# A single-head attention layer: one Q-K weight product, four item banks, and a new order of the batch's items

## The diff under test

The scores are computed from one product of the query and key weights, made once: scores = (A h + a) . h + a term per query row, with A = Wk^T Wq. So the right side of the score matmuls is h itself, and there are no key items. `h_part` becomes a pair, one for each parity of the batch. A term of the key bias that depends on the query row alone shifts the row maximum; it is made by 16 one-column matmuls (`row_terms`) in the second GroupNorm item, and it turns the one small VectorE operation after the row maximum into two, the second waiting for the first. The ring of item banks goes from two to four. The queries move to steps three and four, the GroupNorm items stand alone in step five, and the first output half moves to steps six and seven.

```diff
     ((("v", 0), ("v", 1)), (("v", 2), ("v", 3))),
     ((("out_before", 0),), ()),
     ((("out_before", 1),), ()),
-    ((("k", 0), ("k", 1)), (("k", 2), ("k", 3))),
     ((("q", 0), ("q", 1)), ()),
-    ((("out", 0),), (("gn", 0), ("gn", 1))),
+    ((("q", 2),), (("q", 3),)),
+    ((), (("gn", 0), ("gn", 1))),
+    ((("out", 0),), ()),
     ((("out", 1),), ()),
-    ((("q", 2), ("q", 3)), ()),
 )
...
-FIRST_ITEMS = CB + 4 * CB
+FIRST_ITEMS = CB + 2 * CB
+ITEM_BANKS = 4
...
-        h_part = [sb(f"hs_part{i}", [P, CB, N], F16) for i in range(2)]
+        h_parts = [[sb(f"hs_part{e}{i}", [P, CB, N], F16) for i in range(2)] for e in range(2)]
...
-        item_ps = ctx.enter_context(nc.psum_tensor("item_ps", [P, 2, HALF], F32))
+        item_ps = ctx.enter_context(nc.psum_tensor("item_ps", [P, ITEM_BANKS, HALF], F32))
...
+            def row_terms(e, out):
+
+                for i in range(BLOCKS):
+                    for k in range(CB):
+                        last = nc.tensor.matmul(out[:, i:i + 1], h_parts[e][0][:, k, i * P:(i + 1) * P],
+                                                row_weight[:, k:k + 1], start=(k == 0), stop=(k == CB - 1),
+                                                skip_group_check=True)
+                return last
...
+                    if e is not None and j == CB - 1:
+                        last = row_terms(e, out[:, 12:12 + BLOCKS])
...
                     for qx, kx in ((0, 0), (0, 1), (1, 0)):
                         for half in range(IH):
                             last = nc.tensor.matmul(s_ps[i % 2][:, half, :], q_part[e][qx][:, k, at],
-                                                    k_part[e][kx][:, k, half * HALF:(half + 1) * HALF],
+                                                    h_parts[e][kx][:, k, half * HALF:(half + 1) * HALF],
...
+            for m in range(CB):
+                for k in range(CB):
+                    last = nc.tensor.matmul(s_ps[1][:, 0, m * C:(m + 1) * C], w_full[:, k, WQ + m * P:WQ + (m + 1) * P],
+                                            w_full[:, k, WK:WK + C], start=(k == 0), stop=(k == CB - 1))
+            last.then_inc(wqk_made, 1)
...
-            for x, item in enumerate([("k", j) for j in range(4)] + [("q", j) for j in range(4)]):
-                emit_item(0, 0, item, x % 2, CB + x + 1)
+            pe.wait_ge(wqk_high, 3)
             pe.wait_ge(h_split, CB)
+            row_terms(0, s_ps[1][:, 1, 32:32 + BLOCKS]).then_inc(row_made, 1)
+            for x, item in enumerate([("q", j) for j in range(4)]):
+                emit_item(0, 0, item, (CB + x) % ITEM_BANKS, CB + x + 1)
...
-                    dve.wait_ge(max_link, done)
-                    nc.vector.tensor_scalar(neg_max[:, at], row_max[:, at], -ATT_SCALE, None,
-                                            ALU.mult).then_inc(max_made, 1)
+                    dve.wait_ge(max_link, 2 * done - 1)
+                    if i == 0:
+                        dve.wait_ge(term_made, n + 1)
+                    term = row_term[e][:, i:i + 1]
+                    nc.vector.tensor_scalar(true_max[:, at], row_max[:, at], term, ATT_SCALE, ALU.add,
+                                            ALU.mult).then_inc(max_link, 1)
+                    dve.wait_ge(max_link, 2 * done)
+                    nc.vector.scalar_tensor_tensor(out=neg_max[:, at], in0=term, scalar=ATT_SCALE, in1=true_max[:, at],
+                                                   op0=ALU.mult, op1=ALU.subtract).then_inc(max_made, 1)
```

More of the change, by code:

```diff
@@ L1038 @@
 LAST_ITEMS = len(LAST_ORDER)
-SPLIT_ITEMS = [item for item in ITEM_ORDER if item[0] in "vkq"]
-FIRST_ITEMS = CB + 4 * CB
-assert ITEMS % 2 == 0 and LAST_ITEMS % 2 == 0 and FIRST_ITEMS % 2 == 0
+SPLIT_ITEMS = [item for item in ITEM_ORDER if item[0] in "vq"]
+FIRST_ITEMS = CB + 2 * CB
+ITEM_BANKS = 4
+assert 2 * ITEMS % ITEM_BANKS == 0
 def is_last_batch(n):
@@ L1072, in single_head_layer @@
         w_full = t["shared"]
-        wqk_part = [sb(f"wqk_part{i}", [P, CB, 2 * C], F16) for i in range(2)]
+        wqk_part = [sb(f"wqk_part{i}", [P, CB, C], F16) for i in range(2)]
+        q_bias = sb("q_bias", [P, CB], F32)
+        row_weight = sb("row_weight", [P, CB], F16)
+        bias_product = sb("bias_product", [P, CB], F32)
+        row_bias = sb("row_bias", [P, 1], F32)
+        s_ones = sb("s_ones", [P, P], F32)
+        row_term = [sb(f"row_term{i}", [P, BLOCKS], F32) for i in range(2)]
+        true_max = sb("true_max", [P, 2], F32)
         wov_part = [sb(f"wov_part{i}", [P, CB, C], F16) for i in range(2)]
         bias = sb("o_bias", [P, CB], F32)
-        h_part = [sb(f"hs_part{i}", [P, CB, N], F16) for i in range(2)]
+        h_parts = [[sb(f"hs_part{e}{i}", [P, CB, N], F16) for i in range(2)] for e in range(2)]
         h_full = sb("hs_full", [P, CB, N], F32)
         q_part = [[sb(f"qs{e}{i}", [P, CB, N], F16) for i in range(2)] for e in range(2)]
-        k_part = [[sb(f"ks{e}{i}", [P, CB, N], F16) for i in range(2)] for e in range(2)]
         v_part = [[sb(f"vs{e}{i}", [P, JB, C], F16) for i in range(2)] for e in range(2)]
@@ L1097, in single_head_layer @@
         s_ps = [ctx.enter_context(nc.psum_tensor(f"s_ps{i}", [P, IH, HALF], F32)) for i in range(2)]
-        item_ps = ctx.enter_context(nc.psum_tensor("item_ps", [P, 2, HALF], F32))
-        w_copied = sem("s_w_copied")
+        item_ps = ctx.enter_context(nc.psum_tensor("item_ps", [P, ITEM_BANKS, HALF], F32))
         w_split = sem("s_w_split")
+        wqk_made = sem("wqk_made")
+        wqk_high = sem("wqk_high")
+        product_made = sem("product_made")
+        row_made = sem("row_made")
+        term_made = sem("term_made")
         wov_made = sem("wov_made")
@@ L1130, in single_head_layer, with item_bank_of @@
         END = (B - 1) * ITEMS + LAST_ITEMS + FIRST_ITEMS
+        def item_bank_of(n, e, item):
+            return (FIRST_ITEMS + e * ITEMS + item_place(n, item)) % ITEM_BANKS
         def split_count(n, item):
-            return n * len(SPLIT_ITEMS) + (4 * CB + SPLIT_ITEMS.index(item) + 1)
+            return n * len(SPLIT_ITEMS) + (2 * CB + SPLIT_ITEMS.index(item) + 1)
         def step_count(n, i):
@@ L1167, in _, with split_h @@
         def _(pool):
-            def split_h(n, k):
+            def split_h(n, e, k):
                 pool.wait_ge(h_made, n * CB + (k + 1))
-                nc.gpsimd.tensor_tensor(h_part[1][:, k, :], h_full[:, k, :], h_part[0][:, k, :],
+                nc.gpsimd.tensor_tensor(h_parts[e][1][:, k, :], h_full[:, k, :], h_parts[e][0][:, k, :],
                                         ALU.subtract).then_inc(h_split, 1)
             for k in range(CB):
-                split_h(0, k)
+                split_h(0, 0, k)
             for j in range(2):
@@ L1184, in batch @@
                     if i in (1, 2) and not is_last_batch(n):
-                        split_h(n + 1, i - 1)
+                        split_h(n + 1, 1 - e, i - 1)
                     pool.wait_ge(prob_high, step_count(n, i))
@@ L1211, in high_part @@
                     half, m = j // CB, j % CB
-                    part, b = (q_part, BQ) if what == "q" else (k_part, BK)
-                    nc.scalar.activation(part[e][0][:, m, half * HALF:(half + 1) * HALF], ps, ACT.Identity,
-                                         bias=vec[:, layer, b, m:m + 1]).then_inc(item_high, 1)
+                    nc.scalar.activation(q_part[e][0][:, m, half * HALF:(half + 1) * HALF], ps, ACT.Identity,
+                                         bias=q_bias[:, m:m + 1]).then_inc(item_high, 1)
             def step_items(n, e, items):
                 for item in items:
-                    if item[0] in "vkq":
-                        high_part(n, e if item[0] == "v" else 1 - e, item, item_place(n, item) % 2,
+                    if item[0] in "vq":
+                        high_part(n, e if item[0] == "v" else 1 - e, item, item_bank_of(n, e, item),
                                   item_count(n, item), split_count(n, item))
@@ L1223, in _ @@
                 nc.scalar.activation(credit[:, 4 + i:5 + i], gmat[:, 0:1], ACT.Exp).then_inc(exp_done, 1)
-            for x, item in enumerate([("k", j) for j in range(4)] + [("q", j) for j in range(4)]):
-                high_part(0, 0, item, x % 2, CB + x + 1, x + 1)
+            act.wait_ge(wqk_high, 3)
+            for x, item in enumerate([("q", j) for j in range(4)]):
+                high_part(0, 0, item, (CB + x) % ITEM_BANKS, CB + x + 1, x + 1)
             act.wait_ge(zero_made, 4)
@@ L1258, in item_bank @@
                 return item_ps[:, bank, :]
+            def row_terms(e, out):
[5 more added lines that the diff above has]
+                return last
             def emit_item(n, e, item, bank, count):
                 what, j = item
+                h_part = h_parts[e or 0]
                 if what == "gn":
@@ L1267, in emit_item @@
                     last = nc.tensor.matmul(out[:, 0:12], gmat[:], gn["gstat"][:, j].rearrange("p a b -> p (a b)"),
```

(94 more changed lines are left out.)

## The program it belongs to

```python
h = _group_norm(x, gn_w, gn_b)
hf = h.reshape(B, C, H * W)                      # B = 8, C = 256, H * W = 1024
q = jnp.einsum('oc,bcn->bno', qw, hf) + qb
k = jnp.einsum('oc,bcn->bno', kw, hf) + kb
v = jnp.einsum('oc,bcn->bno', vw, hf) + vb
w_ = jax.nn.softmax(jnp.einsum('bnc,bmc->bnm', q, k) * C ** -0.5, axis=-1)
o = jnp.einsum('bnm,bmc->bnc', w_, v)
o = jnp.einsum('oc,bnc->bon', ow, o) + ob[None, :, None]
return x + o.reshape(B, C, H, W)
```

## Where the time went without the edit

| | |
|---|---|
| median of 3 runs | 2888.04 us (2885.78 to 2889.75) |
| the profiled execution | 2891.79 us, span 2890.1 us |
| mean granted TensorE clock | 0.964 |
| busy, whole span | PE 89%, DVE 69%, ACT 56%, POOL 60% |
| PE busy in 2220 to 2285 us | 58.5 of 65 us, granted clock 1.00 |
| PE busy in 2285 to 2350 us | 58.9 of 65 us, granted clock 0.95 |
| PE busy in 2350 to 2415 us | 59.7 of 65 us, granted clock 0.97 |
| row maximum L1457 (DVE), mean | 1221 ns |
| exp L1233, scaling L1238, fp16 copy L1245 (ACT), means | 1114, 1149, 1045 ns |
| query item, high part L1213 (ACT) and low part L1384 (DVE), means | 682, 747 ns |

### Profiler output for the unedited kernel

How to read it: one execution, slowest core, us unless ns; L and a number is a source line. 1 busy time by engine, 2 the same in 40 slices (tenths; PEclk the granted TensorE clock), 3 DMA queues, 4 the chain that set the end, 5 groups by cost and what they waited for, 6 DMA issues and landing times. The chain is left out here.

```text
span 2890.1 us, 69049 instructions
## 1 busy us (share of the span) xinstructions
PE 2571.9 (89%) x25218; PEld 1347.3 (47%) x25218; DVE 1989.6 (69%) x2310; ACT 1630.0 (56%) x2890; POOL 1726.3 (60%) x1148
## 2 busy tenths in 40 slices
PE   3699999999999999999999899999889988996989
PEld 1244444444444444444444444444334444442986
DVE  5787877878787787877878778787155555553344
ACT  1366666666666666666666666666535555544202
POOL 3377777777777777777777677777733233322230
PEclk8799999999999999999999999999999999998999
DMA  4011111010111101111011111101013333334432
GB/s 167 23 24 24 32 28 34 24 24 23 24 42 28 24 23 24 28 27 39 23 24 24 24 38 26 30 24 38 1 30 70 62 65 65 63 62 86 110 89 116
DMA packets 211832, 125.31 MB, mean 43 GB/s; under 512 B 149696, under 2 KB 182464, under 8 KB 211136
## 3 DMA queue, kind: packets, MB, share of 16 engines
q1 hardware_dynamic: 211520, 120.94, 17.7%
HBM read 28.33 MB, written 8.39 MB: 13 GB/s over the span
## 5 line engine op out<-in xcount | busy, mean ns | idle before, releaser
L437 POOL TENSOR_TENSOR pair_sum<-probs 128x1024 f32<-128x1024 f32 x512 | 1212.4, 2368 | 556.3 <-ACT probs L511 556.3
L511 ACT ACTIVATE probs<-ring_ps 128x512 f32<-128x512 f32 x2048 | 1112.1, 600 | 604.1 <-PE ring_ps L704 599.7
L849 DVE TENSOR_REDUCE part_max<-quad_ps 128x4 f32<-128x2048 f32 x512 | 1169.6, 2284 | 229.3 <-PE quad_ps L694 224.5
L704 PE MATMUL ring_ps<-q_stack,k_stack 97*128 97x256 f16 x4096 | 643.7, 278 | 7.7 <-ACT probs L511 5.9
L716 PE MATMUL avs_ps<-probs,v_keys 128*32 128x256 f32 x8224 | 561.5, 391 | 2.2 <-POOL pair_sum L437 2.2
L704 PEld LDWEIGHTS ring_ps<-q_stack,k_stack 97*128 97x128 f16 x4096 | 306.6, 98 | 390.8 <-issue 222.3
L1191 POOL TENSOR_TENSOR prob_part<-prob,prob_part 128x1024 f16<-128x1024 f32 x64 | 136.2, 2127 | 361.9 <-ACT prob_part L1245 361.9
L694 PE MATMUL quad_ps<-k_high,q_high 32*128 32x512 f16 x2048 | 209.3, 399 | 132.9 <-DVE part_max L849 91.9
L721 PE MATMUL avs_ps<-pair_sum,ones 128*32 128x256 f32 x4112 | 320.5, 384 | 0.0
L716 PEld LDWEIGHTS avs_ps<-probs,v_keys 128*32 128x32 f32 x8224 | 216.8, 110 | 205.6 <-issue 103.8
L1329 PE MATMUL s_ps<-ks,qs 128*128 128x512 f16 x768 | 184.5, 392 | 22.3 <-DVE qs L1384 22.2
(11 more groups left out here) (244 smaller groups left out, 3457.2 us busy)
## 6 DMA issues: line engine op xcount, KB each, us to landing
q_stack<-q_high SPq DMA_DIRECT2D x256, 64.0 KB, 2.0
k_stack<-k_high SPq DMA_DIRECT2D x256, 64.0 KB, 2.0
style<-style_in SPq DMA_DIRECT2D x16, 1024.0 KB, 10.0
X<-x_in SPq DMA_DIRECT2D x8, 1024.0 KB, 15.5
q_stack<-q_low SPq DMA_DIRECT2D x128, 64.0 KB, 2.0
k_stack<-k_low SPq DMA_DIRECT2D x128, 64.0 KB, 2.0
out<-X SPq DMA_DIRECT2D x8, 1024.0 KB, 4.0
probs<-w_in SPq DMA_DIRECT2D x2, 1024.0 KB, 8.6
```

What stands on the lines that cost most here:

```text
L437: nc.gpsimd.tensor_tensor(pair_sum[step % 2][:], probs_of[:, :, 0:QUARTER], probs_of[:, :, QUARTER:2 * QUARTER], ALU.add).then_inc(add_don ...
L511: nc.scalar.activation(probs[step % 4][:, g, :], bank_of(s, step, g, is_last(u)), ACT.Exp, scale=HEAD_SCALE).then_inc(act_free, 1)
L704: last = nc.tensor.matmul(out[:, kb * QUARTER:(kb + 1) * QUARTER], k_stack[s][0:MAX_ROW + 1, g, j * P:(j + 1) * P], q_stack[s][0:MAX_ROW + ...
L849: nc.vector.reduce_max(part_max[:, :, i, half], quad_ps[:], AX.X).then_inc(quad_free, 1)
```

## Expected

TensorE was taken to bound the single-head layer; 3.5 us saved per batch gives 25 us over seven batches, plus some 5 us prologue and 1 us last batch, about 31 us in all: 2857 us, between 2842 and 2873.

## Measured

Run time went down by 0.58%.

| | before | after |
|---|---|---|
| median, runs | 2889.75 us, 5 | 2873.07 us, 5 (2867.95 to 2875.67) |
| profiled execution | 2891.79 us, span 2890.1 us | 2873.18 us, span 2871.5 us |
| mean granted TensorE clock | 0.964 | 0.956 |

The ratio of after to before is 0.9942, 95% interval 0.9928 to 0.9955: 16.7 us faster. The forecast was 31 us.

What follows compares the result with a forecast made beforehand.

Steps and rivals of the forecast that it cites:

- TensorE sets the pace, and key matmuls and bank waits come off it in full: Single-head layer, per batch: TensorE limits; removing 24 key matmuls saves 5.2 us, and removing bank and query waits saves 5.7 us.
- A wait of 6.7 us at the GroupNorm item: Step five of a batch: TensorE finishes scores at 10.2 and idles about 6.7 us until the statistics are ready at 16.9.
- Sixteen one-column matmuls, 1.6 us: Work added to each batch: 16 one-column matmuls estimated at 0.1 us each, 1.6 us together.
- The lower clock only replaces the old loss: Scores behind the new idle: slower clock costs about 1.7 us, in place of the old loss behind the 2.96 us idle.
- No other new wait: Per batch: only the GroupNorm idle is new, the small present wait before it goes; batch near 62 us, 3.5 us less.
- The prologue gives 5 us: Prologue of the layer: four items fewer against a few small fp32 matmuls, saving some 5 us.
- The last batch gives 1 us: Last batch of the layer: its value-bank wait goes, saving 1 us.
- The way to a slower kernel: Step six: lower clock throughout, 36 matmuls take 7.7 us instead of 1.7; ends near 2899 us; chance of slower 0.04.

## Afterwards

### Why the prediction was right in direction and too large in size

The kernel became faster by 16.7 us (ratio 0.9942, interval 0.9928 to 0.9955), where 31 us were forecast: 2857 us against a measured 2873.07, 0.07 us past the upper end of the range of 2842 to 2873. Its sum had 25 us for the seven batches between the prologue and the last one, 5 us for the prologue and 1 us for the last batch. The profiles have 13.8 us, a loss of 0.7 us, and 6.75 us. The errors of the last two terms nearly cancel, which is luck; what the total lacks is the 11 us of the batches.

**The main cause of the outcome.** Two gains and one new loss. The change takes 5.2 us of key matmuls off TensorE in every batch, and the four banks and the earlier query items remove its waits for a free bank and for the last queries. Against that stands a new wait of 7.7 us per batch at the GroupNorm item, with a lower clock behind it. Over seven batches TensorE waited 46.6 us before and waits 60.2 us after, so the waits that went were more than paid back. Of the 36 us of matmuls taken away, those 13.6 us, 3 us of one-column matmuls and 6.4 us more of slow scores leave 13; measured are 13.8. In steps three to five TensorE has about 7 us less to do, but the chain of VectorE and ScalarE there did not get shorter: 24.2 us from the row maximum of step three to that of step six, 23.6 before. That this chain sets the time was shown twice. With the fourth query item handled 3 us earlier on ScalarE and VectorE, ahead of the softmax's scaling and copy, and TensorE's work untouched, the kernel took 2853.6 us, 19.5 less. With the query matmuls issued twice, 5.2 us more TensorE work per batch, a batch grew by only 2.0 us.

The net gain needs the four banks. With the banks put back to two and the rest of the change kept, the kernel took 2901.39 us, 28 us more and slower than before (ratio 1.0045). What four banks would have given the kernel before, with its key items, was not run, so how the gain divides between the banks and the rest stays open.

**TensorE sets the pace, and key matmuls and bank waits come off it in full.** The first half was right for the kernel before, where TensorE was busy 58 to 60 of every 65 us. The second failed: after the change TensorE is busy 55.6 of 64.15 us of a batch and no longer limits steps three to five.

**A wait of 6.7 us at the GroupNorm item.** The prediction laid out VectorE's and ScalarE's work from the maximum of step three to the statistics and got the right wait, 1 us short: it is 7.70 us. The missing microsecond is the second small operation behind the row maximum. It was given no time of its own; it has two tensor inputs from SBUF and ended only with the GpSimd operation under way, after 1.60 us in step three and up to 1.82 us elsewhere. Written with one tensor input and a per-partition scalar it took 0.21 us each time, the wait was 6.32 us, and the kernel took 2861.96 us.

**Sixteen one-column matmuls, 1.6 us.** Too high: 0.43 us. The 0.1 us for each had no row behind it.

**The lower clock only replaces the old loss.** This step failed. The prediction set 1.7 us of slow scores behind the new idle against the same 1.7 us behind the old one, as the one batch whose row it read had it (4.45 us for twelve score matmuls). In the changed kernel the twelve score matmuls behind the wait took 4.08 to 5.28 us, in place of 2.75, in each of the seven batches, 14.9 us too much in all. In the kernel before they took 4.45 to 5.30 us behind four of the seven waits and 2.76 us behind the others, 8.5 us too much in all. That is about 0.9 us per batch net; the granted clock of a batch is 0.92, and was 0.95 to 1.00.

**No other new wait.** The prediction named none and took the small wait ahead of the GroupNorm item, 0.7 us per batch, as gone. It moved: the first scores of a batch wait until every item bank has been returned, and the last item is now an output half, so 0.86 us are lost at each boundary. Together the batch saved 2.0 us (466.73 to 452.90 us over seven), not 3.5.

**The prologue gives 5 us.** Failed: it took 28.34 us against 27.60. VectorE's fp16 copy of the identity matrix, 2.52 us before, took 11.41 us, waiting until GpSimd had finished its memsets, and the GroupNorm matmuls and first queries stood behind it. With the memsets held back until the statistics were made, the prologue took 21.05 us, 6.5 less than before the change, and the kernel 2866.06 us.

**The last batch gives 1 us.** Too low: it gave 6.75 us (77.87 to 71.12). There the other items are missing and TensorE waits for the transposes. The output half in step five used to wait 5.45 us for them; one step later it waits 1.86 us. The wait for the last transposes fell from 10.86 to 8.75 us, and TensorE was busy 56.7 us in place of 58.8 with a granted clock of 0.95 in place of 0.89. With output half 0 put back into step five and the rest kept, the last batch took 83.77 us, 20.3 us of it waiting for the transposes, and the kernel 2881.18 us, although that order hides the wait for the statistics.

**The way to a slower kernel**, the lower clock through all of step six, did not happen: the output half behind the slow scores ran at full spacing, 0.22 us from one 512-column matmul to the next.

### What to carry to other kernels

When work is taken from the engine that limits, lay the other engines' chain beside the stretch it is taken from, step by step, before counting the gain: here 5.2 us removed from a stretch whose softmax chain was nearly as long bought about 2 us. Put what the chain must deliver (here the copy of a query item that stands ahead of the statistics) early in the order of the engine that delivers it; that was worth about as much as the change itself. Count the prologue and the last turn of a loop by themselves: the prologue came out 5.7 us worse than forecast and the last batch 5.8 us better, so two errors of the sum hid each other.

### What the runs showed of the hardware

A VectorE operation of 128 elements can cost 1.8 us. With two tensor inputs in SBUF it took 0.16 us in the 24 of 64 cases with no GpSimd operation beside it, and in the other 40 it took 0.55 to 1.82 us and ended together with that operation, which reads SBUF too. With one tensor input and a per-partition scalar it took 0.212 to 0.216 us in all 64 cases, though GpSimd was at work throughout 42 of them. The Trainium skill, in "SBUF — State Buffer", section "Who interferes with whom", says that a VectorE instruction with two SBUF inputs contends with a GpSimd instruction that reads SBUF, and one with at most one such input, outside the two-port modes, does not. The traces of the two forms agree with it; the scalar of the second form lies in SBUF as well and made no difference.

Such a wait can outlast one instruction, and it can strike an operation with a single input. The fp16 copy of a 128x128 matrix took 11.41 us while GpSimd ran the end of one subtraction, two memsets of 3.5 us, two of 1.8 and a few small ones in a row. In five of the six profiles of the changed kernel and its variants with GpSimd's memsets at their old place it took 11.4 us, and in one 0.84 us, with the same instructions up to there; why it goes one way or the other stays open. In both cases it ended 0.1 us after a GpSimd operation: at 2109.90 us after the last memset (2109.82) where it took 11.41 us, at 2101.00 after the subtraction (2100.91) where it took 0.84. In which mode VectorE ran it, no run shows.
